# Four-layer graph kernel: Chebyshev result in two PSUM banks, halved last statistics, one tile of the last norm on ScalarE, another order of work

## Chip, cores and metric

The kernel runs on all 8 cores of one Trainium2 chip. Each core has two of the 16 graphs (q = 0 and 1) and works alone: there is no exchange between cores. The metric is the device time of the slowest core in microseconds (us).

## What is computed

Every graph has 512 nodes with 128 features. Four layers follow each other, each of the form x = x + layer(relu(layernorm(x))):

```python
h = relu(layernorm(x)); x = x + L0(h, adj)   # GAT attention, GIN sum over adj, two-matrix perceptron
h = relu(layernorm(x)); x = x + L1(h, adj)   # out = diag(A) h W0 + offdiag(A) h W1 + bias, A a row softmax
h = relu(layernorm(x)); x = x + L2(h, adj)   # Chebyshev basis: relu(h W0 + L h W1 + T2 h W2 + bias), T2 = 2 L L - 1
h = relu(layernorm(x)); x = x + L3(h, adj)   # pair attention: softmax over pairs, out = att (h Wo) + h Ws
return x
```

L = 1 - D^(-1/2) adj D^(-1/2) is the Laplacian. The Chebyshev layer is computed as h(W0 - W2) + L(h W1 + 2 (L h) W2) + bias.

## The kernel before, in words

A graph is held as four node tiles of 128 nodes by 128 features, so one [128, 512] fp32 PSUM bank holds one intermediate result of one graph. Graph q owns three banks, `bank_a[q]`, `bank_b[q]` and `bank_c[q]`; two more (`prep0`, `prep1`) serve the work on the adjacency, which both graphs share. In TensorE rows the operands of a matmul read "result <- streamed, weights" by tile names, and all banks are called `bank`.

Five engines run at once and meet only at semaphores. On each of them the work is a fixed list of named steps, the table `ORDER` ("pool", "act", "dve", "pe"); `.0` and `.1` are the graphs. An engine takes its steps strictly in that order, so a step that waits holds up everything behind it on its engine. The small instructions of VectorE that depend on each other wait on a chain count (`done`, `after`).

A layer norm is spread over engines: `*_stats` (VectorE, one bn_stats per node tile, L794), `*_join` (four bn_aggr, L800), `*_root` (ScalarE's guess of 1/sqrt by Ln and Exp, L397 and L398, and VectorE's three-instruction refinement, L808 to L814), `*_shift` (VectorE, L825, which frees ScalarE) and `*_apply`: of the four tiles VectorE applies the first ones (L831) and ScalarE the last `ACT_APPLIES[k]` (L456). The norms are named s, f, m, n, p; p is that before the last layer.

The places that the change and the prediction touch, in order of time:

- Attention of the first layer. ScalarE: `exp` (L494), `lap_scale` (L443, four scaled copies of adj that only the Laplacian on POOL needs), `gat_out` (L498, L499), `edge_exp` (L420). VectorE: `pick` (L628, input of edge selection), `pick_ends` (L635), `negmax` (L862, frees `exp`), `weigh` (L867), `heads_stats` (L794), `heads_shift` (L906). POOL: `gin_low` (L335). TensorE: `weigh` (L1213), `heads` (L1220), `gin` (L1168 to L1172).
- Perceptron and adjacency of the second layer. TensorE builds `att_t` in `att_0` to `att_3`, and ScalarE copies each out in two halves (L430). Between them stand the perceptron's `mlp_turn` (L1177; ScalarE L507) and `mlp_out` (L1162; VectorE L919).
- Second layer. VectorE's `att_own` (L752) feeds TensorE's `own_spread` (L1145); then `l1_turn`, `off` (L1168 to L1172, with `l1_high` L512 and `l1_low` L932 as its operands), `own` (VectorE L938), `l1_base` (bias L1155, weights L1162), `l1_out`.
- Chebyshev layer. TensorE: `l2_turn`, `lap`, `u_base`, `u`, `l2_base`, `l2_out` (L1285: 32 matmuls on the high parts; L1291: 16 on the low parts). All four node tiles are summed in `bank_a[q]`, and one semaphore, `n_mix`, goes up behind the last of the 48. VectorE's `l2_out` (L963) then adds relu of the bank to x in one instruction of 512 columns, and `l3_stats` follows.
- Last layer. `l3_turn` (TensorE L1177) needs all four applied tiles; then `pair_*`, `l3_early` (L1332), `l3_late` (L1343) and the two output additions of each graph (L1038, L1042).

## Time and profile before

| | us |
|---|---|
| median of 3 runs | 111.47 (110.32 to 112.3) |
| the profiled execution's own time | 109.64 |
| its span on the slowest core (core 4) | 107.9 |
| spans of the eight cores | 105.7 to 107.9 |
| busy, core 4: PE, PEld, DVE, ACT, POOL | 95.4, 70.2, 81.1, 66.4, 25.3 |

The span runs from the first to the last instruction of one core; the profiled execution took 1.7 us more than its longest span. Busy time is no share of a bound here: the matmul rows overlap, and early in the run TensorE is fed with matmuls on ones that compute nothing (L1052). Rows of a timeline are merged, so a row with x4 covers four instructions. The last number in square brackets is the idle time of the engine before the row, and what ended it.

### The profile page before, as it was taken

To read this page: it belongs to the slowest core of one execution; us is meant where nothing else is said; L and a number is where in the kernel's file an instruction comes from. 1 tells how busy PE (TensorE), PEld (TensorE's weight loads), DVE (VectorE), ACT (ScalarE), POOL (GpSimd) and SP (SyncE) were. 2 spreads that over 40 slices of the span, in tenths; PEclk is the share of its full clock that TensorE was granted. 3 is DMA by queue.
4 is the path that set the end of the run, shared out by engine and by line. 5 is a ranking of instruction groups with operands and counts; after the bars stand their busy time and mean duration, and the time that the engine had idled before them with its cause. 6 is when DMAs were issued, how large, how long until landed. Compare 5 with 4: busy or idle time off the path is not lost.

```text
span 107.9 us, 2178 instructions; the slowest of 8 cores (105.7 to 107.9 us)
## 1 busy us (share of the span) xinstructions
PE 95.4 (88%) x717; PEld 70.2 (65%) x717; DVE 81.1 (75%) x368; ACT 66.4 (62%) x165; POOL 25.3 (23%) x32
## 2 busy tenths in 40 slices
PE   4999999999869679999983999799999997899980
PEld 1346768789549426476761567386995994869980
DVE  0476999399999999999578708955755377969980
ACT  3128999999868434579879951372352534689520
POOL 7500000870044173404990095000000000000000
PEclk9999999999999999999998599999999999999999
DMA  2989950000000000000000000000000000000014
GB/s 50 269 245 237 322 216 9 3 0 0 0 0 6 0 0 3 0 0 0 0 0 0 6 0 0 0 0 0 9 0 0 0 6 0 0 3 0 0 49 146
DMA packets 1748, 4.26 MB, mean 39 GB/s; under 512 B 325, under 2 KB 1098, under 8 KB 1482
## 3 DMA queue, kind: packets, MB, share of 16 engines
q1 hardware_dynamic: 1450, 3.94, 12.1%
q10 hardware_dynamic: 288, 0.20, 0.9%
q8 instruction: 5, 0.08, 0.3%
q14 instruction: 5, 0.04, 0.1%
HBM read 3.61 MB, written 0.52 MB: 38 GB/s over the span
## 4 chain that ended last, share of the span: by engine, by line
PE 57%; DVE 20%; ACT 15%; issue 4%; POOL 1%; DVEq 0%; ACTq 0%; POOLq 0%
PE bank L1162 11%; PE bank L1052 7%; PE bank L1168 5%; PE bank L1169 4%; ACT s_t L489 4%; PE bank L1172 4%; PE bank L1332 4%; PE bank L1177 3%; PE bank L1285 3%; ACT scratch L413 2%; ACT s_e L494 2%; DVE g_pt L867 2%; PE bank L1322 2%; PE bank L1155 2%; PE bank L1291 2%
## 5 line engine op out<-in xcount | busy, mean ns | idle before, releaser
L1052 PE MATMUL bank<-ones 128*128 128x512 f16 x37 | 11.9, 474 | 1.6 <-POOL eps_col L302 1.6
L1162 PEld LDWEIGHTS bank<-w,s_e 128*128 128x128 f32 x64 | 8.2, 191 | 1.6 <-ACT s_e L507 0.7
L1052 PEld LDWEIGHTS bank<-ones 128*128 128x128 f16 x37 | 4.2, 119 | 7.2 <-issue 3.6
L1162 PE MATMUL bank<-w,s_e 128*128 128x128 f32 x64 | 8.5, 276 | 0.0
L335 POOL TENSOR_TENSOR gin_t<-adj_t,gin_t 128x1024 f16<-128x1024 f32 x2 | 4.2, 2146 | 15.1 <-ACT gin_t L408 15.1
L1220 PE MATMUL bank<-s_h,g_pt 128*128 128x128 f32 x64 | 7.6, 277 | 0.0
L1220 PEld LDWEIGHTS bank<-s_h,g_pt 128*128 128x128 f32 x64 | 7.3, 192 | 0.1
L354 POOL TENSOR_TENSOR lap_f<-lap_s,deg_row 128x1024 f32<-128x1024 f32 x2 | 5.2, 2634 | 5.6 <-ACT deg_row L447 5.6
L867 DVE TENSOR_TENSOR g_pt<-bank,adj_t 128x512 f32<-128x512 f32 x8 | 4.9, 677 | 1.6 <-PE bank L1213 1.6
L494 ACT ACTIVATE s_e<-s_e,s_s 128x512 f32<-128x512 f32 x8 | 5.7, 728 | 0.5 <-DVE s_s L862 0.5
L1213 PE MATMUL bank<-ident,s_e 128*128 128x128 f32 x32 | 4.9, 282 | 1.1 <-DVE g_pt L867 1.0
L364 POOL TENSOR_TENSOR lap_t<-lap_f,lap_t 128x1024 f16<-128x1024 f32 x2 | 4.2, 2125 | 5.4 <-ACT lap_t L450 5.4
L1213 PEld LDWEIGHTS bank<-ident,s_e 128*128 128x128 f32 x32 | 3.4, 143 | 2.5 <-ACT s_e L494 2.2
L856 DVE CUSTOM_DVE_ANT_0 s_e<-s_t,gat_mask 128x512 f32<-128x512 f32 x8 | 5.0, 683 | 0.0
L1155 PE MATMUL bank<-bias_hl,bias_pick 128*128 128x512 f16 x10 | 3.8, 378 | 1.4 <-ACT s_e L502 0.8
L932 DVE SCALAR_TENSOR_TENSOR s_t<-g_pt,s_t 128x512 f16<-128x512 f32 x2 | 2.4, 1189 | 3.5 <-ACT s_t L512 3.5
L430 ACT ACTIVATE att_t<-bank 128x512 f16<-128x512 f32 x8 | 4.4, 599 | 0.9 <-PE bank L1139 0.9
L489 ACT ACTIVATE s_t<-bank,s_s 128x512 f32<-128x512 f32 x8 | 4.8, 698 | 0.0
L1177 PE MATMUL bank<-ident,g_pt 128*128 128x128 f32 x24 | 4.1, 299 | 0.5 <-ACT g_pt L456 0.5
L794 DVE BATCH_NORM_STATS2 s_stats<-x_all 128x6 f32<-128x128 f32 x8 | 1.7, 280 | 3.6 <-DMA x_all<-x 3.6
L546 ACT ACTIVATE s_t<-s_t,p_s 128x256 f32<-128x256 f32 x8 | 3.9, 494 | 0.0
L1332 PE MATMUL bank<-s_e,s_t 128*128 128x128 f32 x32 | 3.9, 280 | 0.0
(297 smaller groups left out, 272.8 us busy)
## 6 DMA issues: line engine op xcount, KB each, us to landing
adj_n<-adj_rows SPq DMA_DIRECT2D x1, 1024.0 KB, 8.4
adj_t<-adj_cols SPq DMA_DIRECT2D x1, 1024.0 KB, 11.6
w<-weights SPq DMA_DIRECT2D x1, 576.0 KB, 12.3
x_all<-x SPq DMA_DIRECT2D x2, 256.0 KB, 4.0
out<-x_all SPq DMA_DIRECT2D x4, 128.0 KB, 1.9
w<-weights ACTq DMA_DIRECT2D x1, 192.0 KB, 5.2
rows<-vectors SPq DMA_DIRECT2D x1, 192.0 KB, 9.0
cols<-columns ACTq DMA_DIRECT2D x1, 4.0 KB, 3.4
```

The costliest lines, as they stand in the source:

```text
L354: pool.tensor_tensor(lap_f[:, h], lap_s[:, h], deg_row[:].unsqueeze(1).broadcast_to([P, TH, N]), ALU.mult).then_inc(S["lap_made"], 1)
L489: act.activation(s_t[:, q, t], bank_b[q][:], ACT.Prelu, bias=s_s[:, q, 0, t:t + 1], alpha=0.2).then_inc(S["s_lrelu"], 1)
L494: act.activation(s_e[:, q, t], s_e[:, q, t], ACT.Exp, bias=s_s[:, q, 4, t:t + 1], accum_out=s_s[:, q, 5, t:t + 1]).then_inc(S["s_exp"], 1)
L867: dve.tensor_tensor(g_pt[:, q, :, t * P:(t + 1) * P], tiled(weigh_bank[q][t][:]), adj_t[:, :, t * P:(t + 1) * P], ALU.mult).then_inc(S["g_ ...
L1052: pe.matmul(b[:], ones16[:], ones16[:].unsqueeze(1).broadcast_to([P, T, P]), start=True, stop=True)
L1155: pe.matmul(b[:], bias_pick[:, k], bias_hl[:].unsqueeze(1).broadcast_to([P, T, P]), start=True, stop=False)
L1162: ins = pe.matmul(b[:, c], f[:, c], m, start=(first and t == 0), stop=(last and t == T - 1))
L1168: pe.matmul(b[:], h[:, 0, t], m[:, 0, t], start=(t == 0), stop=False)
L1177: ins = pe.transpose(b[:, t * P:(t + 1) * P], src[:, t], ident[:])
L1213: ins = pe.transpose(weigh_bank[q][t][:, j * P:(j + 1) * P], s_e[:, q, t, j * P:(j + 1) * P], ident[:])
L1220: ins = pe.matmul(bank_a[q][:, t * P:(t + 1) * P], g_pt[:, q, j, t * P:(t + 1) * P], s_h1[:, q, j], start=(j == 0), stop=(j == T - 1))
L1332: ins = pe.matmul(bank_b[q][:, c], p_e[:, q, j, c], p_g[:, q, j], start=False, stop=(j == T - 1 and t == TH - 1))
```

## The change

The result of the Chebyshev layer goes to two banks: node tiles 0 and 1 to `bank_a[q]`, tiles 2 and 3 to `bank_c[q]`. The bias matmul becomes two of 256 columns, and `l2_base` has a wait for `n_1`, the copy that empties `bank_c[q]`. `n_mix` now goes up twice per graph, behind the 8th and the 16th matmul of the low part. VectorE's `l2_out` and `l3_stats` are each split into `_a` (tiles 0, 1) and `_b` (tiles 2, 3). Of the last norm ScalarE applies one tile and VectorE three. The table `ORDER` is another one on all four engines.

```diff
-ACT_APPLIES = {"s": 2, "m": 2, "n": 2, "p": 2}
+ACT_APPLIES = {"s": 2, "m": 2, "n": 2, "p": 1}
...
-        l2_join.1 n_root.1 l2_apply.1 u_low.0 l2_shift.1 pair_masks l2_low.1 l2_out.0 l3_stats.0 l3_join.0
+        n_root.1 l2_shift.1 l2_apply.1 u_low.0 l2_out_a.0 l2_out_b.0 l2_low.1 l3_stats_a.0 l3_stats_b.0
...
             def join(q, k):
-                after(f"{k}_stats.{q}")
+                after(f"p_stats_b.{q}" if k == "p" else f"{k}_stats.{q}")
...
-                elif name == "l2_out":
-                    dve.wait_ge(S["n_mix"], q + 1)
-                    done(dve.scalar_tensor_tensor(out=x_all[:, q], in0=tiled(bank_a[q][:]), scalar=0.0,
-                                                  in1=x_all[:, q], op0=ALU.max, op1=ALU.add), f"x3.{q}")
-                elif name == "l3_stats":
-                    after(f"x3.{q}")
-                    halves_of(q, "p", lambda t: x_all[:, q, t])
+                elif name in ("l2_out_a", "l2_out_b"):
+                    h = half_of(name)
+                    b, part = (bank_a, 1) if name == "l2_out_a" else (bank_c, 2)
+                    dve.wait_ge(S["n_mix"], 2 * q + part)
+                    done(dve.scalar_tensor_tensor(out=x_all[:, q, h], in0=tiled(b[q][:])[:, h], scalar=0.0,
+                                                  in1=x_all[:, q, h], op0=ALU.max, op1=ALU.add), f"x3{name[-2:]}.{q}")
+                elif name in ("l3_stats_a", "l3_stats_b"):
+                    h = half_of(name)
+                    after(f"x3{name[-2:]}.{q}")
+                    for t in range(h.start, h.stop):
+                        ins = dve.bn_stats(stats["p"][:, q, t], x_all[:, q, t])
+                    done(ins, f"p_stats{name[-2:]}.{q}")
                 elif name == "l3_join":
+                    after(f"p_stats_a.{q}")
                     join(q, "p")
...
                 elif name == "l2_base":
                     pe.wait_ge(S["n_hT"], q + 1)
-                    add_bias(bank_a[q], B_L2)
-                    by_weight(bank_a[q], n_hT[:, q], w_l2d[:], last=False)
+                    pe.wait_ge(S["n_1"], q + 1)
+                    for b, k in ((bank_a, 0), (bank_c, TH)):
+                        pe.matmul(b[q][:, k * P:(k + TH) * P], bias_pick[:, B_L2],
+                                  bias_hl[:].unsqueeze(1).broadcast_to([P, TH, P]), start=True, stop=False)
+                    for t in range(T):
+                        c = slice(t * P, (t + 1) * P)
+                        pe.matmul((bank_a if t < TH else bank_c)[q][:, c], n_hT[:, q, c], w_l2d[:], start=False,
+                                  stop=False)
                 elif name == "l2_out":
...
-                            ins = pe.matmul(bank_a[q][:, c], lap_t[:, 0, j, c], n_u[:, q, 1, j], start=False,
-                                            stop=(t == T - 1 and j == T - 1))
-                    ins.then_inc(S["n_mix"], 1)
+                            ins = pe.matmul((bank_a if t < TH else bank_c)[q][:, c], lap_t[:, 0, j, c],
+                                            n_u[:, q, 1, j], start=False, stop=(t % TH == TH - 1 and j == T - 1))
+                        if t % TH == TH - 1:
+                            ins.then_inc(S["n_mix"], 1)
```

Three places of the new order follow. The same lines have numbers 1 to 14 higher in the changed kernel (1 on ScalarE).

**First place: ScalarE in the first layer's attention.** `s_t` are the score tiles of graph 1, `lap_s` is `lap_scale`, `s_h` the copy of the projection, `s_e` with `s_s` the exponentials, `edge_w` with `small` is `edge_exp`. Before:

```order
L489 ACTIVATE s_t<-bank,s_s 128x512 x4
L443 ACTIVATE lap_s<-adj_t,small 128x512 x4
L484 ACTIVATE s_h<-bank 128x512
L494 ACTIVATE s_e,s_s<-s_e,s_s 128x512 x4
L405 ACTIVATE gin_eye<-ident,own_share 128x128
L397 ACTIVATE g_rstd<-g_rstd,eps_col 128x4
L398 ACTIVATE g_rstd<-g_rstd 128x4
L437 ACTIVATE gin_t<-gin_diag 128x4x128
L420 ACTIVATE edge_w,small<-edge_w,small 128x128 x4
L422 ACTIVATE small<-small 128x4
```

In the changed kernel, from the same point:

```order
L490 ACTIVATE s_t<-bank,s_s 128x512 x4
L485 ACTIVATE s_h<-bank 128x512
L495 ACTIVATE s_e,s_s<-s_e,s_s 128x512 x4
L406 ACTIVATE gin_eye<-ident,own_share 128x128
L438 ACTIVATE gin_t<-gin_diag 128x4x128
L398 ACTIVATE g_rstd<-g_rstd,eps_col 128x4
L399 ACTIVATE g_rstd<-g_rstd 128x4
L444 ACTIVATE lap_s<-adj_t,small 128x512 x4
L499 ACTIVATE s_e<-s_t 128x512
L500 ACTIVATE g_hg<-s_t 128x512
L421 ACTIVATE edge_w,small<-edge_w,small 128x128 x4
L423 ACTIVATE small<-small 128x4
```

`lap_s` is moved from ahead of the exponentials to behind the first graph's root, and the edge exponentials from ahead of `gat_out.0` (`s_e<-s_t` and `g_hg<-s_t`) to behind it.

**Second place: ScalarE while the adjacency tiles are copied out.** `att_t` are the copies, `s_e<-bank,cols` is the perceptron's `mlp_turn.1`, `m_rstd` the root of graph 0's next norm. Before:

```order
L430 ACTIVATE att_t<-bank 128x512 x2
L507 ACTIVATE s_e<-bank,cols 128x512
L430 ACTIVATE att_t<-bank 128x512 x2
L397 ACTIVATE m_rstd<-m_mv,eps_col 128x4
L398 ACTIVATE m_rstd<-m_rstd 128x4
L430 ACTIVATE att_t<-bank 128x512 x4
```

In the changed kernel:

```order
L431 ACTIVATE att_t<-bank 128x512 x2
L398 ACTIVATE m_rstd<-m_mv,eps_col 128x4
L399 ACTIVATE m_rstd<-m_rstd 128x4
L431 ACTIVATE att_t<-bank 128x512 x2
L508 ACTIVATE s_e<-bank,cols 128x512
L431 ACTIVATE att_t<-bank 128x512 x4
```

`mlp_turn.1` comes after the second pair of copies, not ahead of it; on TensorE `mlp_out.1`, which needs it, stands behind `att_2` and not ahead of it.

**Third place: VectorE at the end of the Chebyshev layer of graph 1.** The rows start with the two additions to x from the two banks. In the changed kernel:

```order
L966 SCALAR_TENSOR_TENSOR x_all<-bank,x_all 128x256 x2
L972 BN_STATS p_stats<-x_all 128x6 x4
L801 BN_AGGR p_mv<-p_stats 128x2 x4
L809 SCALAR_TENSOR_TENSOR p_rstd<-p_mv,p_rstd 128x4
L812 SCALAR_TENSOR_TENSOR p_rstd<-p_rstd 128x4
L815 SCALAR_TENSOR_TENSOR p_rstd<-p_rstd 128x4
L826 SCALAR_TENSOR_TENSOR p_rstd<-p_mv,p_rstd 128x4
L832 TENSOR_SCALAR g_pt<-x_all,p_mv,p_rstd 128x128 x3
```

Before, the first row was one of 512 columns and the last had x2; the statistics and joins between them are as many instructions as before.

## Rows read from the trace of the kernel before

**Rows 1.** spans and mean granted TensorE clocks by core

```profile
core 3: 107.0 us, clock 0.994
...
core 4: 107.9 us, clock 0.984
```

**Rows 2.** page, part 4: the chain that ended last, by engine (core 4)

```profile
PE 57%; DVE 20%; ACT 15%; issue 4%; POOL 1%; DVEq 0%; ACTq 0%; POOLq 0%
```

**Rows 3.** timeline of ACT, core 3, attention: start, us, engine, line, operation, tiles, count, [idle]

```profile
24.64 2.60 ACT L443 ACTIVATE lap_s<-adj_t,small 128x512 f32<-128x512 f32 x4
...
28.90 0.72 ACT L494 ACTIVATE s_e<-s_e,s_s 128x512 f32<-128x512 f32 x1 [1.17 <-DVE s_s L862]
...
37.36 0.63 ACT L498 ACTIVATE s_e<-s_t 128x512 f16<-128x512 f32 x1 [1.52 <-DVE s_t L906]
```

**Rows 4.** timeline of PE, core 3, second layer

```profile
59.72 0.39 PE L1145 MATMUL bank<-own_diag,ones 128*128 128x512 f16 x1 [1.81 <-DVE own_diag L752]
...
68.34 0.38 PE L1155 MATMUL bank<-bias_hl,bias_pick 128*128 128x512 f16 x1
```

**Rows 5.** timeline of PE, core 3, last norm

```profile
86.77 1.06 PE L1291 MATMUL bank<-s_e,lap_t 128*128 128x128 f16 x16
...
92.34 0.63 PE L1177 MATMUL bank<-ident,g_pt 128*128 128x128 f32 x4 [0.47 <-ACT g_pt L456]
```

**Rows 6.** timeline of DVE, core 3, last norm

```profile
87.86 0.69 DVE L963 SCALAR_TENSOR_TENSOR x_all<-bank,x_all 128x512 f32<-128x512 f32 x1 [0.76 <-PE bank L1291]
...
91.21 0.60 DVE L831 TENSOR_SCALAR g_pt<-x_all,p_mv,p_rstd 128x128 f32<-128x128 f32 x2
...
101.71 0.42 DVE L1038 TENSOR_TENSOR x_all<-bank,x_all 128x256 f32<-128x256 f32 x1
```

**Rows 7.** timeline of ACT, core 3, last norm

```profile
91.32 0.88 ACT L456 ACTIVATE g_pt<-x_all,p_rstd 128x128 f32<-128x128 f32 x2 [0.55 <-DVE p_rstd L825]
```

**Rows 8.** timeline of DVE, core 3, attention of the first layer

```profile
19.32 2.76 DVE L628 TENSOR_SCALAR ge<-krow,small 128x128 f32<-128x128 f32 x4
...
27.30 1.13 DVE L635 SCALAR_TENSOR_TENSOR pick_t<-krow,small,ge 128x128 f16<-128x128 f32 x4
...
32.00 2.45 DVE L867 TENSOR_TENSOR g_pt<-bank,adj_t 128x512 f32<-128x512 f32 x4
...
37.24 0.89 DVE L794 BATCH_NORM_STATS2 g_stats<-bank 128x6 f32<-128x128 f32 x4
```

**Rows 9.** timeline of ACT, core 3, perceptron and adjacency tiles

```profile
53.66 0.78 ACT L507 ACTIVATE s_e<-bank,cols 128x512 f32<-128x512 f32 x1
...
54.32 1.09 ACT L430 ACTIVATE att_t<-bank 128x512 f16<-128x512 f32 x2
...
57.51 1.09 ACT L430 ACTIVATE att_t<-bank 128x512 f16<-128x512 f32 x2 [0.29 <-PE bank L1139]
...
63.90 0.62 ACT L512 ACTIVATE s_t<-g_pt 128x512 f16<-128x512 f32 x1
```

**Rows 10.** timeline of DVE, core 3, second layer

```profile
55.69 0.69 DVE L919 SCALAR_TENSOR_TENSOR x_all<-bank,x_all 128x512 f32<-128x512 f32 x1 [1.83 <-PE bank L1162]
...
58.90 0.76 DVE L752 TENSOR_TENSOR own_diag<-att_t,ident 128x512 f16<-128x512 f16 x2
...
67.52 0.68 DVE L938 SCALAR_TENSOR_TENSOR s_t<-bank,att_own 128x512 f32<-128x512 f32 x1
```

**Rows 11.** timeline of POOL, core 3, then the view of line L628 (ns min/median/max)

```profile
19.77 4.34 POOL L335 TENSOR_TENSOR gin_t<-adj_t,gin_t 128x1024 f16<-128x1024 f32 x2 [15.53 <-ACT gin_t L408]
...
L628 DVE TENSOR_SCALAR ge<-krow,small x4: 283/286/2168, 19.3 to 19.9; 128x128 f32<-128x128 f32 x4
```

**Rows 12.** timeline of PE, core 4, own_spread

```profile
58.60 0.49 PE L1145 MATMUL bank<-own_diag,ones 128*128 128x512 f16 x1 [1.80 <-DVE own_diag L752]
```

**Rows 13.** stretches of core 4: PE, PEld, DVE, ACT, POOL busy; clock; DMA; GB/s

```profile
56.60:58.60 2.00, 0.21 (x4) 0.03 (x1) 1.88 (x12) 1.97 (x6) 0.01 (x1) 1.00 0.00 0
58.60:62.10 3.50, 3.50 (x11) 1.90 (x12) 2.56 (x10) 3.16 (x5) 0.07 (x1) 0.52 0.02 5
```

67 lines of the change are left out of this document (34 added, 33 removed).

## The prediction

> **What bounds the kernel now.** I read the spans by core first. Core 4 is the longest with 107.9 us and has the lowest mean clock; core 3 follows with 107.0 us [rows 1]. So I work the sum on core 3, the slowest core without a slow stretch inside the program, and treat core 4 as a case apart. The chain that ended last is TensorE for 57%, VectorE for 20% and ScalarE for 15% [rows 2]: two kinds of stretch, those in which TensorE runs through, and those in which it waits for a norm or a softmax. A reader should see three waiting stretches: the attention of the first layer (24 to 38 us), where ScalarE waits 1.17 us for VectorE ahead of `exp.1` and 1.52 us ahead of `gat_out.0` [rows 3]; the step into the second layer, where TensorE stands 1.81 us ahead of `own_spread` [rows 4]; and the last norm of graph 1, where VectorE's addition waits for the last matmul and `l3_turn.1` then waits for ScalarE's second tile [rows 5, 6]. A gain must come out of one of these and must not be taken back by the next.
>
> **The functional part.** The low part of `l2_out.1` is 16 matmuls that start at 86.77 and release VectorE at 87.86 [rows 5, 6]. Half of them finish about 0.45 us before the rest. Before, one addition of 512 columns took 0.69 us; an addition of 256 columns from a bank takes 0.42 us [rows 6]. The first half now runs beside the last eight matmuls, and only the second half, 0.35 to 0.42 us, follows them. The end of the additions moves from 88.55 to about 88.25, a gain of 0.3 us; the statistics no longer wait for the addition just ahead of them, worth some 0.05. Together 0.35 us. The two bias matmuls stream the same 512 columns, and the new wait for `n_1` stands behind `u`, which waits for it already: nothing.
>
> Beside the row on the halves, 0.42 against 0.69, the Trainium skill (VectorE: DVE Perf Modes, section on the TRN2 errata) says that an instruction pays a fixed cost, so that small tiles pay it more often; the row agrees, two halves being 0.84 us of work. It speaks against the split only where VectorE has no idle time, and by it alone the sum would be 0.15 us worse.
>
> Graph 0's halves stand ahead of `l2_low.1` now. `l2_out_b.0` ends about 0.5 us later than `l2_low.1` would have started, but TensorE first has the eight matmuls of `lap.1` on the high part, 512 columns each: covered.
>
> **One tile on ScalarE.** ScalarE's two tiles took 0.88 us from 91.32 and end at 92.20; VectorE's two took 0.60 us from 91.21, 0.26 us from one start to the next [rows 6, 7]. With three, VectorE ends at 91.21 + 0.60 + 0.26 = 92.07, and ScalarE with one at about 91.8. `l3_turn.1` starts 0.13 us earlier. The price is 0.26 us on VectorE ahead of graph 0's first pair mask. ScalarE is busy with `l3_turn.1` until its exponentials can use that mask, so it is covered; if not, it takes the 0.13 back. Up to here the change gives 0.48 us on the last norm.
>
> **The new order in the attention.** `lap_scale`, 2.60 us from 24.64, leaves the place ahead of `exp.1` [rows 3]. It is not what `exp.1` waited for: that was VectorE's `negmax.1`, and ScalarE stood idle 1.17 us. What counts is what stands on VectorE ahead of `negmax.1`. `pick_ends`, 1.13 us from 27.30, stays there [rows 8]. From its end, 28.43, to `exp.1` at 28.90 lie 0.47 us, in which `late_2` and `column_counts` run; without them about 0.2 are left. `pair_weights` and two more small ones have left the place behind `weigh.0`, another 0.3 (an estimate: three short instructions). Together 0.6 us. So `exp.1` starts at 28.3 and not at 28.90, `weigh.1` at about 31.4 and not 32.00, and `gat_out.0` at about 36.7 instead of 37.36 [rows 3, 8]. `lap_scale` now runs from about 34.0 to 36.5, hidden by a slack of 0.2 us.
>
> Then the gain is spent. The small steps `late_3` to `edge_negmax`, two `recip`s and `late_none` now stand between `heads_shift.0` and `heads_stats.1`. The latter started at 37.24 [rows 8]. Nine instructions of about 0.08 us each, from one start to the next, are 0.75 us (an estimate, after the 0.47 above): 36.6 + 0.75 = 37.35. ScalarE has the four exponentials of `edge_exp` between `gat_out.0` and graph 1's root, which ends near 39.9, when VectorE asks for it. `heads_shift.1` and `gin.1` come as before. I book 0, with ends of -0.65 (all of it kept) and +0.3.
>
> `mlp_base.0` moves into TensorE's wait ahead of `gin.1` and fills it. After `gin.1` TensorE now waits for ScalarE instead: 0.
>
> **The new order around the adjacency tiles.** `mlp_turn.1` was copied at 53.66, ahead of the copies at 54.32 [rows 9]. Now the second copies and the root of graph 0 stand ahead of it, so it comes at about 55.4; `mlp_out.1` on TensorE also stands behind `att_2`. VectorE's addition, at 55.69 [rows 10], then comes at about 57.1, 1.4 us later, and after it the statistics, `l1_apply.0` and `att_own` in a row: 59.2 for the last and not 58.90 [rows 10]. But `l1_turn.0` is now ahead of `own_spread`, so TensorE has four transposes to do while it waits, 0.63 us by the row of the like step [rows 5], about 0.45 of it before the next can start; `off.0` starts at about 60.4, 0.2 us early. Everything queued on ScalarE behind `att_own` (`lap_high`, `l1_apply.1`, the copy of `off.0`) is late: `l1_high.1`, at 63.90 before [rows 9], at about 64.3. VectorE takes `l1_low.1`, `l1_out.0` and `own.1` behind it. `column_none` has left that chain (0.17 back), so `own.1`, at 67.52 [rows 10], moves to about 67.75, and the bias of `l1_base.1` from 68.34 [rows 4] to about 68.5. Loss 0.15 us; ends -0.3 (ScalarE's slips are hidden) and +1.0 (all of the 1.4 less what `l1_turn.0` fills).
>
> **The start.** `pair_weights` goes ahead on TensorE and VectorE's chain to `scores.0` holds it, about +0.15 us, behind which ScalarE's own chain is the later one; two fills fewer ahead of them let `x_turn.0` go earlier, but core 3's `degrees` waits for the adjacency itself. So 0; a core whose adjacency lands early gains up to 0.4.
>
> The four instructions of L628 show a place where much more could go. They take 283 to 286 ns, but the last took 2168 ns, from the moment POOL's `gin_low` began at 19.77 [rows 8, 11]; `pick` as a whole cost 2.76 us. The Trainium skill (SBUF — State Buffer, section on the two separate sides) says that VectorE and GpSimd share one port pair as an exclusive lock, and the loser waits for the whole instruction. By that rule `pick` would be free if it began 0.25 us earlier against POOL. Worked from the rows it starts within 0.1 us of 19.32 as before, since `late_0` has left and `own_share` has come. TensorE's own `weigh.0` would then limit the gain to about 0.5 us.
>
> **Sum, core 3:** -0.35 - 0.13 + 0.15 + 0 = -0.33 us, 107.0 to 106.7. The profiled execution stood 1.7 us over its longest span, which a sum leaves alone. Its own time, 109.64, is below all three runs and 1.8 below their median. I put the difference on the median: 111.47 - 0.33 = 111.1 us. No change, since about 2% (2.2 us) is what a measurement of this kernel can tell from none.
>
> **Rivals.**
>
> A, the second layer is late (slower). The mechanism is the one above: `mlp_out.1` behind `att_2`. It decides once `l1_high.1` slips by more than 0.3 us, for then `own.1` holds TensorE ahead of `l1_base.1`. With the whole 1.4 us passed on, less 0.45 for `l1_turn.0`, less the 0.48 gained at the end: +0.5 us; and if the new idle stretch ahead of `l1_base.1`, 1.5 us then, brings the clock down as below, 2.0 more: 112.0 to 114.0. For it: ScalarE's copies at 54.32 follow `mlp_turn.1` without idle [rows 9]. Against it: `lap_high` has no reader until the third layer. 0.2.
>
> B, the clock stays up. Core 4 granted 1.00 in the stretch in which TensorE was busy for 0.21 of 2.00 us, and 0.52 in the next 3.50 us [rows 13]: half of 2.4 GHz. It led core 3 by 59.72 - 58.60 = 1.12 us there [rows 4, 12] and ended 0.9 behind [rows 1], so the stretch cost about 2.0 us. The median lies 1.8 us above the profile, so in most runs the slowest core may pay it. With `l1_turn.0` ahead and `att_3` behind `mlp_out.1`, TensorE stands still for 1.5 us rather than 1.9. If that is short enough, the runs lose up to 2.0 us beside the 0.33: 109.1 to 110.2. Against it: the idle stretch is still there. 0.2.
>
> C, the gain of the attention is kept: the small instructions find idle time, and `heads_stats.1` starts 0.65 us early; `pick` escapes POOL for another 0.5. 110.0 to 110.5. For it: VectorE's small rows overlap by half. Against it: `gin.1` then finds TensorE on `mlp_base.0`. 0.15.
>
> My forecast has 0.45. Its own range is 110.3 to 111.8. For 8 in 10 over all cases I go from 109.0 (B's end) to 112.4 (A without the clock).
>
> Chances: faster by over 2% (below 109.2) comes from B's lower third and C with B, 0.12. Slower by over 2% (above 113.7) from A with the clock, 0.04. Within 2%, 0.84.
>
> **What would show it.** In the changed kernel on an ordinary core: additions of 0.42 us in pairs, the first one starting before the last matmul; one ScalarE tile and three of VectorE ahead of `l3_turn.1`; `exp.1` 0.6 us earlier but `heads_stats.1` at the same time; VectorE's addition of `mlp_out.1` over 1 us later; TensorE idle 1.3 to 1.6 us ahead of `l1_turn.0` and a wait of 0.2 to 0.5 us ahead of `l1_base.1`. I am wrong if `heads_stats.1` comes 0.5 us early, if `l1_base.1` is late by over 0.5 us, or if `lap_scale` delays `gat_out.0`.

## The result

The changed kernel takes 112.09 us (median of 20 runs, 111.03 to 113.31), the kernel before 110.89 us beside it (20 runs, 109.38 to 114.27). Here and below a ratio compares only the runs of each kernel within 1.5% of its fastest in which no die was slowed by over 1%, so it can differ from the quotient of the medians. It is 1.0127 here, with a 95% interval of 1.0087 to 1.0166: slower by 1.3%, 1.4 us. The forecast was 111.1 us and no change; the time lies inside the range of 109.0 to 112.4, but on the other side of what was booked.

A time is that of the slowest of eight cores, and each run also gives the span and the mean granted clock of each core. So beside the times I use two numbers of every kernel: the median span of the cores whose clock was 0.992 or more ("full-clock span"), and the share of core spans with a clock below 0.987 ("low cores"). The kernel before, over the 97 runs taken beside the experiments: full-clock span 106.4 us, 26% low cores, with a median span of 108.8. The changed kernel: 108.4 us, 53%, 109.7. On a full-clock core it is thus 2.0 us slower, where the medians differ by 1.2 us; the kernel before had a low core in 85 of the 97 runs, which hid part of it. Medians are over all runs.

Spans of the changed kernel's profiled execution (111.03 us); the kernel before has its own in [rows 1]:

```profile
core 3: 108.6 us, clock 1.000
core 4: 108.7 us, clock 0.995
core 5: 109.3 us, clock 0.978
```

The chain that ended last, on core 5, by engine; [rows 2], of core 4 of the kernel before, has TensorE at 57% and VectorE at 20%:

```profile
PE 47%; DVE 27%; ACT 11%; DMA 8%; issue 4%; SPq 1%; ACTq 0%
```

TensorE's share is ten points lower, VectorE's seven higher. The waits of core 3 between 50 and 55 us (engine and line, what it waited for, total, times, longest) say where:

```profile
ACT s_e L478 <- DVE f_rstd L826: 2.5, 1, 2.5
PE bank L1144 <- DVE edge_wt L763: 2.4, 1, 2.4
```

VectorE's timeline of core 3 at that place:

```profile
48.43 1.29 DVE L759 TENSOR_TENSOR late_dhl<-ident,late_w 128x512 f16<-128x512 f16 x2
49.64 0.15 DVE L809 SCALAR_TENSOR_TENSOR f_rstd<-f_mv,f_rstd 128x4 f32<-128x4 f32 x1
50.03 0.16 DVE L815 SCALAR_TENSOR_TENSOR f_rstd<-f_rstd 128x4 f32<-128x4 f32 x1
50.22 2.27 DVE L826 SCALAR_TENSOR_TENSOR f_rstd<-f_mv,f_rstd 128x4 f32<-128x4 f32 x1
52.41 0.68 DVE L763 TENSOR_TENSOR edge_wt<-bank,edge_wt 128x512 f16<-128x512 f32 x1
```

POOL's `lap0` and `lap1` in the view of line L355 (ns min/median/max, first and last start), then in its timeline:

```profile
L355 POOL TENSOR_TENSOR lap_f<-lap_s,deg_row x2: 2337/2349/2361, 50.1 to 52.4; 128x1024 f32<-128x1024 f32 x2
```

```profile
50.13 4.66 POOL L355 TENSOR_TENSOR lap_f<-lap_s,deg_row 128x1024 f32<-128x1024 f32 x2 [6.70 <-ACT deg_row L448]
```

The last step of `f_root.1`, four numbers in each partition, took 0.16 us in the kernel before and takes 2.27 us here, 2.24 to 2.27 on all eight cores. POOL's first `lap0` instruction began 0.09 us ahead of it and ended at 52.47 us, and the step at 52.49. `edge_low` is queued behind it now, and TensorE's `att_0` and ScalarE's `mlp_apply.1` wait for the two:

```profile
52.52 1.51 ACT L478 ACTIVATE s_e<-bank,f_rstd 128x128 f32<-128x128 f32 x4 [2.53 <-DVE f_rstd L826]
53.35 0.38 PE L1144 MATMUL bank<-edge_wt,one_hot 128*128 128x512 f16 x1 [2.37 <-DVE edge_wt L763]
```

And after TensorE's standstill the clock falls on four of the eight cores of this profile (1, 2, 5 and 7), not on core 3. Core 5 in three stretches (busy time of PE, PEld, DVE, ACT and POOL; clock; DMA):

```profile
50.10:52.50 2.40, 0.36 (x1) 0.00 (x0) 2.40 (x2) 0.48 (x2) 2.40 (x2) 1.00 0.00 0
52.80:56.50 3.70, 3.66 (x24) 2.74 (x24) 2.80 (x11) 2.81 (x8) 3.70 (x5) 0.58 0.00 0
56.60:60.00 3.40, 3.22 (x30) 2.28 (x28) 1.10 (x4) 2.48 (x5) 0.08 (x1) 0.97 0.00 0
```

After 2.4 us with TensorE busy for 0.36, the granted clock is 0.58 over the next 3.7 us: for most of them 1.2 and not 2.4 GHz. Core 5 led core 3 by 0.5 us at `heads_shift.0` and ended 0.7 us behind it, so the low clock cost it some 1.2 us.

The attention shows the same mechanism with the opposite sign. `pick`, 2.76 us in [rows 8] and on four cores of the kernel before, 0.87 on its other four, escapes POOL's `gin_low` on all eight cores of the changed kernel; on core 3:

```profile
18.54 0.86 DVE L629 TENSOR_SCALAR ge<-krow,small 128x128 f32<-128x128 f32 x4
19.57 4.24 POOL L336 TENSOR_TENSOR gin_t<-adj_t,gin_t 128x1024 f16<-128x1024 f32 x2 [15.34 <-ACT gin_t L409]
```

The functional part, in the last norm of graph 1 on core 3 (before: [rows 5 to 7]):

```profile
88.39 1.06 PE L1304 MATMUL bank<-s_e,lap_t 128*128 128x128 f16 x16
89.04 0.87 DVE L966 SCALAR_TENSOR_TENSOR x_all<-bank,x_all 128x256 f32<-128x256 f32 x2 [0.58 <-PE bank L1304]
92.51 0.86 DVE L832 TENSOR_SCALAR g_pt<-x_all,p_mv,p_rstd 128x128 f32<-128x128 f32 x3
92.70 0.49 ACT L457 ACTIVATE g_pt<-x_all,p_rstd 128x128 f32<-128x128 f32 x1
93.44 0.64 PE L1184 MATMUL bank<-ident,g_pt 128*128 128x128 f32 x4
```

The first addition starts while the matmuls still run; the second ends 1.52 us after the first of the 16 matmuls, where the single one ended 1.78 us after it. Three tiles are VectorE's, and from `lap.1` to `l3_turn.1` it takes 12.38 us where it took 12.90.

One table holds the rest. It gives the start of a step, in us from the start of `scores.0` on ScalarE, on the earliest of the eight cores of the profiled execution, which no low clock and no early accident has met. So on the side of the kernel before it shows a core whose `pick` had escaped POOL, unlike core 3.

| step | before | after | func_only | pool_wait | best_3 |
|---|---|---|---|---|---|
| exp.1 | 13.73 | 13.10 | 13.73 | 13.05 | 13.09 |
| heads_shift.1 | 25.82 | 25.62 | 25.83 | 25.56 | 25.69 |
| gin.1 | 27.77 | 27.95 | 27.78 | 27.90 | 27.63 |
| edge_turn | 32.74 | 33.29 | 32.75 | 33.22 | 32.61 |
| att_0 | 36.87 | 39.08 | 36.89 | 36.93 | 36.75 |
| mlp_out.1, addition | 40.51 | 44.26 | 40.53 | 42.64 | 40.38 |
| off.0 | 45.40 | 47.58 | 45.41 | 45.90 | 45.45 |
| own.1 | 52.31 | 54.83 | 52.33 | 53.19 | 52.76 |
| l3_turn.1 | 77.15 | 79.15 | 76.62 | 77.51 | 77.04 |

### The profile page after: what moved, and what is told of

It is laid out like the page before. It is cut to its first block, busy times and chain, and to the rows that moved or that the text cites. A ratio compares the mean times of both kernels' runs of the same rounds, so it can differ in the third digit from the quotient of the medians.

```text
span 109.3 us, 2188 instructions; the slowest of 8 cores (108.4 to 109.3 us)
## 1 busy us (share of the span) xinstructions
PE 94.3 (86%) x719; PEld 70.2 (64%) x719; DVE 83.7 (77%) x372; ACT 65.8 (60%) x163; POOL 25.2 (23%) x32
## 4 chain that ended last, share of the span: by engine, by line
PE 47%; DVE 27%; ACT 11%; DMA 8%; issue 4%; SPq 1%; ACTq 0%
PE bank L1169 10%; DMA adj_n<-adj_rows 8%; PE bank L1346 3%; PE bank L1227 3%; PE bank L1298 3%; PE bank L1175 3%; PE bank L1184 2%; PE bank L1179 2%; PE bank L1176 2%; DVE edge L601 2%; ACT s_e L495 2%; DVE f_rstd L826 2%; DVE g_pt L868 2%; PE bank L1315 2%; PE bank L1336 2%
## 5 line engine op out<-in xcount | busy, mean ns | idle before, releaser
L1059 PE MATMUL bank<-ones 128*128 128x512 f16 x37 | 11.1, 442 | 1.6 <-POOL eps_col L303 1.6
L365 POOL TENSOR_TENSOR lap_t<-lap_f,lap_t 128x1024 f16<-128x1024 f32 x2 | 4.7, 2364 | 8.7 <-ACT lap_t L451 8.7
L355 POOL TENSOR_TENSOR lap_f<-lap_s,deg_row 128x1024 f32<-128x1024 f32 x2 | 4.7, 2352 | 6.7 <-ACT deg_row L448 6.7
L1144 PE MATMUL bank<-edge_wt,one_hot 128*128 128x512 f16 x8 | 3.7, 463 | 2.5 <-DVE edge_wt L763 2.4
L1162 PE MATMUL bank<-bias_hl,bias_pick 128*128 128x512 f16 x8 | 3.0, 380 | 2.1 <-ACT s_e L503 1.6
L478 ACT ACTIVATE s_e<-bank,f_rstd 128x128 f32<-128x128 f32 x8 | 3.0, 462 | 2.5 <-DVE f_rstd L826 2.5
L1175 PE MATMUL bank<-gin_t,s_e 128*128 128x512 f16 x8 | 3.0, 378 | 1.2 <-ACT s_e L499 1.2
```

Of the source, the lines that this page charges most:

```text
L355: pool.tensor_tensor(lap_f[:, h], lap_s[:, h], deg_row[:].unsqueeze(1).broadcast_to([P, TH, N]), ALU.mult).then_inc(S["lap_made"], 1)
L365: pool.tensor_tensor(lap_t[:, 1, h], lap_f[:, h], lap_t[:, 0, h], ALU.subtract).then_inc(S["lap_low"], 1)
L1059: pe.matmul(b[:], ones16[:], ones16[:].unsqueeze(1).broadcast_to([P, T, P]), start=True, stop=True)
L1175: pe.matmul(b[:], h[:, 0, t], m[:, 0, t], start=(t == 0), stop=False)
```

## The experiments

The kernel before ran beside each group and took 111.07 us (first group, up to `front_new`), 110.64 (up to `best_1`), 110.50 (up to `best_3`), 110.92 (up to `fill_moved`) and 110.60 (last).

| run | median us | ratio [95%] | full-clock span | low cores |
|---|---|---|---|---|
| deg_late | 112.02 | 0.992 [0.984, 1.001] | 107.7 | 18% |
| lap_split | 109.20 | 0.982 [0.971, 0.993] | 106.7 | 3% |
| func_only | 110.71 | 0.993 [0.986, 0.999] | 105.9 | 28% |
| front_new | 112.49 | 1.014 [1.004, 1.023] | 108.2 | 45% |
| fill_before | 109.97 | 0.995 [0.990, 1.001] | 107.0 | 2% |
| fill_after | 113.26 | 1.014 [1.001, 1.026] | 108.4 | 9% |
| gin_split | 111.09 | 1.010 [1.002, 1.019] | 106.5 | 31% |
| best_1 | 112.22 | 1.015 [1.009, 1.021] | 108.7 | 9% |
| turn_first | 111.32 | none | 106.5 | 22% |
| pool_wait | 110.83 | none | 106.8 | 41% |
| best_2 | 111.35 | 1.007 [1.003, 1.011] | 106.4 | 57% |
| best_3 | 110.72 | 1.002 [0.998, 1.006] | 106.0 | 51% |
| tail_old | 110.90 | 1.013 [1.007, 1.020] | 107.0 | 23% |
| fill_3 | 109.69 | 1.002 [0.998, 1.005] | 106.7 | 9% |
| fill_moved | 110.70 | 1.006 [1.000, 1.012] | 106.1 | 21% |
| fill_wide | 108.81 | 0.991 [0.987, 0.996] | 105.8 | 1% |
| pool_wait_2 | 111.08 | none | 106.7 | 40% |

Four to twelve runs each; where there is no ratio there were too few. The full-clock span of the kernel before was 106.2 to 106.4 us in four of the groups and 106.7 in that of `tail_old`, `fill_3` and `fill_moved`.

### POOL's lock: deg_late, lap_split, front_new, pool_wait

```diff
 act:  ... f_root.1 edge_high
-      deg_row mlp_apply.1 att_0
+      mlp_apply.1 deg_row att_0
```

> The changed kernel with one move: on ScalarE, deg_row (the copy that releases POOL's lap0) goes behind mlp_apply.1. In the changed kernel POOL starts lap0 at 50.13 on core 3 and VectorE's last step of f_root.1 (128x4, 0.16 us elsewhere) starts at 50.22 and ends at 52.49, with the end of POOL's first instruction. Theory P (VectorE waits for POOL's running instruction): here f_root.1 ends near 50.4, the scaled copies of mlp_apply.1 start at about 50.5 and not at 52.52, att_0 at about 51.2 and not at 53.35, and the kernel is 1.5 to 2.2 us faster than the changed one, so 0.1 to 1.0 us faster than the kernel before; POOL's lap0, now from about 52.1, may hold the steps of m_root.0 instead, at no cost as VectorE had 0.9 us idle behind them. Theory O (the loss is the order of edge_low, mlp_turn.1 and mlp_out.1 alone): the last step of f_root.1 stays at 2.2 us or the time stays within 0.5 us of the changed kernel.

Measured on core 3: `mlp_apply.1` at 50.21 us, as expected, and `att_0` at 52.36, 0.8 us earlier against `scores.0` and not 2.1, as it now waits 1.60 us for `deg_row`, whose bank it needs. Full-clock spans fell by 0.7 us. `f_root.1` is free, which is theory P's mark, but the cure brought a wait of its own, and the 1.5 to 2.2 us expected did not come: the median, 112.02 us, is that of the changed kernel. Most of its runs had a core of 109 us and more with a low clock; in the profile that is core 2, which was late from the start (`scores.0` at 17.4 us against 13.3 to 14.1 on the others).

```diff
-pool.tensor_tensor(lap_f[:, h], lap_s[:, h], deg_row[...], ALU.mult).then_inc(...)
+for t in range(h.start, h.stop):
+    for c in (slice(0, N // 2), slice(N // 2, N)):
+        ins = pool.tensor_tensor(lap_f[:, t, c], lap_s[:, t, c], deg_row[:, c], ALU.mult)
```

> The changed kernel, with POOL's two multiplications of lap0 and lap1 (128x1024, 2.33 us each) cut into eight of 128x256. Theory P: VectorE's last step of f_root.1 waits for one short instruction only, 0.4 to 0.7 us instead of 2.27; TensorE's idle time ahead of att_0 falls from 2.37 to about 0.8 us, and the time by 1.2 to 1.8 us. POOL's eight pieces take 4.8 to 5.4 us together where the two took 4.66. Theory O: the step still takes about 2.2 us, whatever POOL's instructions are, and the time stays within 0.5 us of the changed kernel.

The same step of VectorE, and POOL's pieces, on core 3:

```profile
50.58 0.63 DVE L828 SCALAR_TENSOR_TENSOR f_rstd<-f_mv,f_rstd 128x4 f32<-128x4 f32 x1
50.48 5.51 POOL L357 TENSOR_TENSOR lap_f<-lap_s,deg_row 128x256 f32<-128x256 f32 x8 [6.68 <-ACT deg_row L450]
```

The same step takes 0.63 us when POOL's instruction is a quarter as wide, and 2.27 when it is whole: VectorE waits for the instruction that runs, to its end. I call this wait POOL's lock. The full-clock span fell from 108.4 to 106.7 us. This shows the size: 1.7 us with every order left as it was, in four runs. The median, 109.20 us, is low for a second reason: only 1 of the 32 core spans had a low clock, which stays unexplained.

The Trainium skill (SBUF — State Buffer, section on the two separate sides) names two kinds of VectorE operation that need the pair of ports shared with GpSimd: those in a mode with two ports, and those with two inputs in SBUF; whoever starts first keeps it for the whole instruction. The trace agrees for the second kind with 2.27, 0.63 and, below, 2.83 us, and the additions that read a bank (0.68 us at 53.01, inside POOL's second instruction) did not wait.

```diff
 dve:  ... mlp_join.1
-      late_w_low late_diag f_root.1 mlp_shift.1 edge_low mlp_out.0 ...
+      edge_low f_root.1 late_w_low mlp_shift.1 late_diag mlp_out.0 ...
```

(and the old order of ScalarE and TensorE between the same places)

> The changed kernel, with the order of the kernel before on ScalarE, VectorE and TensorE from mlp_join.1 to own_spread (edge_low ahead of f_root.1, late_diag behind it, mlp_turn.1's copy ahead of att_1's, own_spread ahead of l1_turn.0); the new order of the attention and the functional part stay. Theory P with the gain of the attention kept: shift.1 0.9 to 1.1 us earlier than in the kernel before as in the changed kernel, f_root.1 done before POOL begins lap0, and from there on the old distances, with 0.5 us from the last norm: 1.2 to 1.6 us faster than the kernel before, if no new collision comes, and 2.5 to 3 us faster than the changed kernel. Theory O: the same. If a step of f_root.1 or m_root still takes over 1 us, POOL has found another place and up to 2 us of it are lost.

It was not 1.2 us faster than the kernel before but 1.4% slower. All steps of `f_root.1` are clean, and `late_diag` behind them is not, in the view of its line on core 3 and in POOL's:

```profile
L759 DVE TENSOR_TENSOR late_dhl<-ident,late_w x2: 684/1758/2833, 49.8 to 50.4; 128x512 f16<-128x512 f16 x2
L355 POOL TENSOR_TENSOR lap_f<-lap_s,deg_row x2: 2369/2586/2803, 50.3 to 52.7; 128x1024 f32<-128x1024 f32 x2
```

In the kernel before, on core 3:

```profile
L758 DVE TENSOR_TENSOR late_dhl<-ident,late_w x2: 684/684/685, 50.6 to 51.2; 128x512 f16<-128x512 f16 x2
L354 POOL TENSOR_TENSOR lap_f<-lap_s,deg_row x2: 2353/2636/2918, 51.1 to 54.0; 128x1024 f32<-128x1024 f32 x2
```

There `lap0` began at 51.15 us, within 0.01 us of the second instruction of `late_diag`; that one was not held, and POOL's took 2.92 us instead of 2.35: POOL waited. Here POOL is about 0.1 us ahead of the second one, and VectorE waits. The kernel before stood that close to the same loss.

```diff
 elif name in ("lap0", "lap1"):
     pool.wait_ge(S["deg_row"], 1)
+    pool.wait_ge(S["e_low"], 1)
```

> The changed kernel, with one wait more on POOL: lap0 starts when VectorE has done edge_low, which stands behind f_root.1. Nothing else is touched: deg_row is copied as early as in the changed kernel, so no bank is held longer. Theory P (f_root.1 was late because VectorE waited for POOL's lap0): its last step takes 0.16 us and not 2.27, edge_low ends about 2.1 us earlier, att_0 starts at about 51.2 and not at 53.35 on core 3, POOL's lap0 at about 51.1; the full-clock spans go from 108.4 to 106.3 to 107.0 us, the low clocks ahead of att_0 vanish, and the time is 1.8 to 2.8 us below the changed kernel's, ratio to the kernel before 0.98 to 0.995. POOL may then hold m_root.0's steps, with 0.9 us of slack behind them. Theory O (the order alone): ratio stays at 1.008 to 1.017.

> The run pool_wait again, in more rounds, as it had four times and no ratio: the changed kernel with POOL's lap0 behind edge_low. Full-clock spans of 106.8 us (the changed kernel had 108.4), a quarter to a half of the core spans low, median 110.5 to 111.0 us, so 1.1 to 1.6 us below the changed kernel's 112.09 and within 0.3% of the kernel before. Were its first four runs lucky: 111.5 or more.

`f_root.1` and `edge_low` are free of it on core 3, `att_0` starts with 0.28 us of idle time instead of 2.37, and the lock takes another step:

```profile
50.77 0.16 DVE L827 SCALAR_TENSOR_TENSOR f_rstd<-f_mv,f_rstd 128x4 f32<-128x4 f32 x1
50.85 0.68 DVE L764 TENSOR_TENSOR edge_wt<-bank,edge_wt 128x512 f16<-128x512 f32 x1
54.11 2.28 DVE L810 SCALAR_TENSOR_TENSOR m_rstd<-m_mv,m_rstd 128x4 f32<-128x4 f32 x1 [0.66 <-ACT m_rstd L400]
```

Over ten runs the two give a median of 111.04 us, full-clock span 106.7, 40% low cores. That is 1.05 us below the changed kernel, where 1.8 to 2.8 were expected of `pool_wait` (`pool_wait_2`, expected at 110.5 to 111.0 us, took 111.08); the low clocks did not go, and in the traces they now come behind the 1.83 us in which TensorE stands ahead of `l1_turn.0`. By the table, `att_0` comes 2.15 us earlier than in the changed kernel and `own.1` only 1.64 us: the wait in `m_root.0` takes 0.51 back. From `att_0` to `own.1` it takes 16.26 us here, 15.75 in the changed kernel and on all eight cores of `lap_split`, and 15.44 in the kernel before and `func_only`. So of the 0.86 us left against `func_only` at `own.1`, 0.51 are the wait in `m_root.0`, which the changed kernel has not, and 0.31 are the new order of the adjacency tiles.

### The parts: func_only, gin_split, tail_old

```diff
-ACT_APPLIES = {"s": 2, "m": 2, "n": 2, "p": 2}
+ACT_APPLIES = {"s": 2, "m": 2, "n": 2, "p": 1}
-... l2_out.1 l3_stats.1 ...
+... l2_out_a.1 l2_out_b.1 l3_stats_a.1 l3_stats_b.1 ...
```

(with the code of the two banks; every other name stays in the old order)

> The kernel before in its own order, with only the functional part of the change: the Chebyshev result in two banks, the sums and the next statistics in pairs, and one ScalarE tile of the last norm instead of two. By the prediction's steps 0.48 us faster than the kernel before on each core (0.35 and 0.13); in the two traces the way from lap.1 to l3_turn.1 is 12.38 against 12.90 us. Theory F (this part is sound and the loss is all in the new order): ratio 0.993 to 0.998. Rival G (the halves cost more elsewhere, or the first norm shift is overtaken by graph 0's chain): ratio 1.000 or more.

`l3_turn.1` comes 0.53 us earlier and nothing ahead of `lap.1` moves; the ratio of 0.993 has an interval just below 1. Theory F holds: this part is worth the 0.5 us that the prediction gave it. `best_3` shows what the new attention gains beyond it without `mlp_base.0` ahead of `gin.1`: 0.14 us at `edge_turn`.

```diff
-pool.tensor_tensor(gin_t[:, 1, h], adj_t[:, h], gin_t[:, 0, h], ALU.subtract).then_inc(...)
+for t in range(h.start, h.stop):
+    for c in (slice(0, N // 2), slice(N // 2, N)):
+        ins = pool.tensor_tensor(gin_t[:, 1, t, c], adj_t[:, t, c], gin_t[:, 0, t, c], ALU.subtract)
```

> The kernel before, with POOL's two subtractions of gin_low (128x1024, 2.17 us each) cut into eight of 128x256. Theory P (VectorE waits for POOL's running instruction): the last of the four instructions of pick, 2.17 us before, takes 0.3 to 0.8 us, and pick 1.2 to 1.5 instead of 2.76; weigh.0 on VectorE is then held by TensorE and starts 0.4 to 0.9 us earlier, and the whole attention with it: shift.1 0.4 to 1.0 us earlier against scores.0, and the spans of cores with a full clock 0.3 to 0.9 us shorter. Ratio 0.992 to 0.997. Theory O: pick keeps its 2.17 us and nothing moves.

`pick` took 0.87 us on six cores and 1.29 on two, but POOL's eight pieces took 5.08 us instead of 4.34, and on core 3 a piece of `scores.1` (L858, 0.68 us elsewhere) fell among them with 1.22 us. `heads_shift.1` came 26.37 to 26.54 us after `scores.0`, no earlier than in the kernel before (25.83 to 26.51). Cutting POOL's work moves the meetings as well as shortening them; the expected gain did not come.

```diff
-l3_out_a.0 late_low.0 late_low.1 l3_out_a.1 l3_out_b.0 l3_out_b.1
+late_low.0 l3_out_a.0 late_low.1 l3_out_a.1 l3_out_b.0 l3_out_b.1
```

(on `pool_wait`, with TensorE's late matmuls in the order of the kernel before as well)

> The run pool_wait with one part more undone: the end of the program in the order of the kernel before (late_low.0 ahead of l3_out_a.0, l3_out_a.1 behind late_low.1 with TensorE's late matmuls in graph order). In the traces, from the end of the last addition to the end of the span lie 2.45 us in the old order and 2.75 to 2.85 in the new one, where the store of l3_out_a.1 is issued 0.03 us before that end and not 0.34. Theory T (SyncE's issues queue up behind a late first half): the last issue starts 0.13 us and not 0.45 us behind the last addition, and the full-clock spans are 0.3 us below pool_wait's 106.9. With pool_wait the changed kernel's full-clock span of 108.4 then comes to 106.6 by undoing the two. Ratio to the kernel before 0.995 to 1.005. Rival: the last addition itself is later by as much: spans as pool_wait.

Inconclusive. SyncE's third store did start 0.44 us ahead of the last addition's end, but on seven of eight cores it took 0.86 to 1.12 us instead of 0.43, and the full-clock span was 107.0 us, 0.3 above the kernel before in the same group. What held it is the subject of the last group. What stands are the traces: from the last addition to the end of the span the old order takes about 2.45 us where nothing holds a store, the new one at least 2.75 (3.09 to 3.30 in the changed kernel), with its last three issues in a row. On core 3 of the changed kernel:

```profile
104.84 0.34 SPq L285 DMA_DIRECT2D out<-x_all  x1
105.23 0.43 SPq L283 DMA_DIRECT2D out<-x_all  x1
105.70 0.45 SPq L285 DMA_DIRECT2D out<-x_all  x1
```

### TensorE's clock: turn_first, fill_before, fill_after, best_1 to best_3

```diff
-att_2 att_3 own_spread l1_turn.0 off.0
+att_2 att_3 l1_turn.0 own_spread off.0
```

> The kernel before, with one move on TensorE: l1_turn.0 ahead of own_spread. Rival B of the prediction by itself: ScalarE's tile of l1_apply.0 ends at 59.39 on core 3 and own_diag at 59.66, so TensorE's idle time, 1.81 us ahead of own_spread, becomes about 1.5 us. Theory K (a shorter idle stretch keeps the clock up, as the 1.58 us of the run lap_split did): the share of cores below a mean clock of 0.987, about a quarter in the kernel before, falls to under 5%, spans of the others unchanged within 0.2 us, and the time is 0.5 to 1.2 us shorter, ratio 0.989 to 0.996. Theory O: as many low cores, ratio 0.998 to 1.002.

Idle 1.59 us ahead of `l1_turn.0` on core 3 and still 22% low cores. This is rival B as the prediction put it. In these four runs 0.2 us less of standstill did not buy it.

```diff
+elif name == "fill_mid":          # behind att_3
+    warm_up(6, bank_c[1])
```

> The kernel before, with six matmuls on ones (128x512, 0.22 us apart, into a bank that nobody reads) behind att_3 on TensorE, where it stands 1.81 us ahead of own_spread. Nothing else moves, and they end before own_diag does. In the runs of the kernel before, the cores whose mean granted clock is 0.992 or more have a median span of 106.3 us, those below 0.987 one of 108.7, and nearly every run has such a core. Theory K (that idle time brings the clock down on some core of nearly every run): hardly a core below 0.987 is left, spans of the others unchanged within 0.2 us, the longest of eight about 107.0 instead of 108.9, and the time 1.5 to 2.0 us shorter (ratio 0.982 to 0.987). Rival (the clock falls whatever TensorE does there): as many low cores, ratio 0.998 to 1.002.

Low cores went from 26% (22% in the same group) to 2% and the median from 110.64 to 109.97 us, so the standstill does bring the clock down. But the full-clock spans rose by 0.6 us, and a third of the gain expected was left.

```diff
+elif name == "fill_mid":          # behind mlp_base.1, in the changed kernel
+    warm_up(9, bank_c[0])
```

> The changed kernel, with nine such matmuls on ones (1.94 us) behind mlp_base.1, in the 2.37 us in which TensorE waits ahead of att_0. It parts the two costs of POOL's lock: lateness stays, the clock's part goes. In the changed kernel's profile the cores 1, 2, 5 and 7 have half the clock from about 54 to 57 us, the others not, and the last output addition starts 0.4 to 0.8 us later on cores 1, 2 and 5 than on core 3. Theory K: no low core is left there, spans stay near 108.5 us on all cores, and the time goes down by 0.3 to 0.9 us. If only the lateness counted: no difference. If the fills delayed att_0: slower.

Low cores fell from 53% to 9%, the full-clock span stayed at 108.4 us: lateness and clock are two costs. The time is not shown to be better (111.07 us at best, against 111.03), as three of its four runs had one core that was late with a clock of 0.970 or 0.985, of 112.7 us in the profile. There that core was late from the start: its `scores.0` began at 19.0 us, those of the others at 13.4 to 14.7.

```diff
 front_new
+lap0 and lap1 in eight pieces, as in lap_split
+fill_mid behind att_3, as in fill_before
```

> The kernel of the run front_new (functional part, new order of the attention, old order of the second layer), with lap0 and lap1 cut into eight of 128x256 and the six matmuls on ones behind att_3. Theory P: late_diag, whose second half took 2.83 us there, takes at most 1.3 us more than its 1.28 in all; shift.1 as early as in front_new; no low clock ahead of own_spread. From the kernel before: 106.3 less 1.0 (attention), less 0.4 (functional part), plus 0.3 to 0.6 (short waits for POOL) gives 105.2 to 105.6 us on a core with full clock, and a time of 107.2 to 108.2 us, ratio 0.97 to 0.98. Should VectorE meet POOL in several of its eight pieces, up to 1.5 us come back.

Missed: 108.7 us. `late_diag` took 1.82 us as expected, but POOL's pieces ran into `m_root.0` with `lap_eye` (1.19 us for a step of 0.16), and the last stores were late on five cores, up to 2.4 us for one issue.

```diff
 func_only
-att_3 own_spread l1_turn.0
+att_3 l1_turn.0 own_spread
+pool.wait_ge(S["late_w"], 1)      # ahead of lap0
```

> The kernel before in its own order, with the functional part, l1_turn.0 ahead of own_spread, and POOL's lap0 waiting for late_diag (it began 0.05 us ahead of its second half). Expected: full-clock spans as in the run func_only, 105.9 us, plus up to 0.3 where lap_eye now meets the root of m; the low clocks gone by theory K: longest core near 106.7, time 108.2 to 108.9 us, ratio 0.976 to 0.985. Without theory K: 0.990 to 0.995, as func_only.

```diff
 best_2
-act, dve: old order up to mlp_apply.0 and heads_shift.1
+act, dve: new order up to mlp_apply.0 and heads_shift.1
+pe: new order up to gin.0
```

> best_2 with the new order of the attention on VectorE and ScalarE up to heads_shift.1 and mlp_apply.0, and TensorE's new start, but mlp_base.0 behind gin.1. VectorE's pick is then done before POOL begins gin_low, as in the changed kernel (0.86 us and not 2.76, on the half of the cores where it met POOL, worth 0.65 us there), and shift.1 comes 25.6 to 26.0 us after scores.0 and not 25.8 to 26.5. Expected: spans 0.2 to 0.6 us below best_2 and a ratio of 0.973 to 0.982. If the small steps between heads_shift.0 and heads_stats.1 and the later copies of graph 1 take it back: as best_2 within 0.2%.

Both missed by the same step. POOL's wait for `late_diag` pushes `lap0` and `lap_eye` on to the root of m, and TensorE stands 1.94 and 1.87 us ahead of `l1_turn.0`: over half of the cores low. Across the runs the share mostly goes with the longest idle time on core 3 between `att_0` and `off.0`: under 0.5 us 1 to 2%, 1.16 us 9%, 1.8 us 23 to 41%, 1.9 us 51 and 57% (`fill_moved`, which lost its clock elsewhere, is left out). The two kernels that stand 2.3 and 2.4 us ahead of `att_0`, `front_new` and the changed one, have 45 and 53%. Between 1.2 and 1.8 us there is no order: 9% at 1.34 us (`best_1`), 3% and 9% at 1.58 (`lap_split`, `fill_after`), 22% at 1.59 (`turn_first`), 18% at 1.69 (`deg_late`). Several of these have only four runs, a core that was late from the start counts among the low ones, and the difference stays unexplained.

### The last stores: fill_3, fill_moved, fill_wide

```diff
 func_only, behind att_3
+    warm_up(3, bank_c[1])
```

> The run func_only with three matmuls on ones behind att_3 (0.65 of the 1.81 us in which TensorE stands there). Theory K: the clock stays up as in fill_before, since what is left of the idle time is 1.2 us: under 5% of core spans with a mean clock below 0.987, where func_only had 16% and the kernel before 25%. Theory L (the last stores wait for an instruction load on queue q8, which fill_before's twelve more instructions on TensorE brought to 102 to 104 us on all eight cores): with six more the load may come there too, and then spans are 0.5 to 1.0 us above func_only's 106.0; if it doesn't, they stay at 106.0 and the time is 107.8 to 108.8 us, ratio 0.975 to 0.985. With the load: 0.985 to 0.992.

```diff
 func_only, behind att_3
+    warm_up(4, bank_c[1])
-WARM_UP = (11, 6)
+WARM_UP = (9, 4)
```

> The run func_only with four matmuls on ones behind att_3, and four fewer at the start (nine and four where there were eleven and six), so TensorE has as many instructions ahead of its last stretch as in func_only. Theory K: low clocks under 5%. Theory L: the end of the program as in func_only, from the last addition to the end of the span 2.45 to 3.0 us, spans 106.0 us, time 107.8 to 108.6 us, ratio 0.974 to 0.983. Rival: the start needs its matmuls, and a low clock there costs more than it saves: spans above 106.5.

```diff
 func_only, behind heads.1, gin.0 and att_3
+    warm_up(4, bank_c[0])
+    warm_up(3, bank_c[0])
+    warm_up(7, bank_c[1])
```

> The run func_only with fourteen matmuls on ones in TensorE's waits: four ahead of gin.0 (0.98 us idle), three ahead of mlp_in.0 (0.78 us), seven behind att_3 (1.81 us). Theory K: low clocks under 5% of core spans, as in fill_before. Theory L: with fourteen more instructions ahead of it the last instruction load on queue q8, at 103 us in fill_3 and at 106 to 109 in func_only and fill_moved, comes at 101 to 102 us, where it delays at most the first store of graph 0, which has 1.3 us until the next; from the last addition to the end of the span 2.45 to 2.7 us, full-clock spans 106.0 us, time 107.8 to 108.8 us, ratio of the medians 0.973 to 0.982. If the load stays at 103: tails of 3 to 3.8 us, spans 106.7 and a time of 109.5 as in fill_3.

`fill_3` had 9% low cores where under 5% were expected, full-clock spans of 106.7 us as forecast for the case that the load comes, and a median of 109.69 us against 110.92 for the kernel before. `fill_moved` had 21% and not under 5%, and 110.70 us where 107.8 to 108.6 were expected: missed.

In `fill_3`, the DMA queues from 102 to 105 us (packets, MB, share), first two lines for core 3, the last, which is all there is, for core 4:

```profile
q1 hardware_dynamic: 418, 0.38, 37.7%
q8 instruction: 1, 0.02, 1.9%
...
q1 hardware_dynamic: 576, 0.52, 53.0%
```

And SyncE's last issue on core 3 and on core 4:

```profile
103.59 1.36 SPq L285 DMA_DIRECT2D out<-x_all  x1
...
103.49 0.45 SPq L285 DMA_DIRECT2D out<-x_all  x1
```

Core 3 has an instruction load of 0.02 MB on queue q8 in that stretch and an issue of 1.36 us; core 4 has no load, and 0.45 us. Core 6 has the load at 102.1 us and no long issue. In `fill_before` all eight cores had the load between 102 and 105 us and all had an issue of 0.64 to 1.96 us. In `fill_moved`, with as many matmuls ahead of the end as `func_only`, it came at 107 us or later on all eight and every issue was 0.45 us at most; in `func_only` itself three cores had it between 101.8 and 104.7 us and an issue of 0.67 to 0.91. This is where `fill_before`'s 0.6 us are: from the last addition to the end of the span it takes 3.3 us in the mean of its cores and 2.7 in the kernel before. That the load is what holds an issue is not shown: in `lap_split` all eight cores had one between 101.5 and 103.5 us, and no issue of a store was over 0.46 us. `fill_moved` met its rival instead: with four matmuls fewer at the start, three cores lost the clock at 9 to 20 us, and none behind `att_3`. Core 3 has

```profile
12.00:14.00 2.00, 1.13 (x4) 0.30 (x3) 1.94 (x8) 1.94 (x8) 0.00 (x0) 1.00 0.73 196
16.00:18.00 2.00, 2.00 (x10) 1.43 (x9) 2.00 (x7) 1.31 (x4) 0.00 (x0) 0.55 0.74 302
```

`fill_wide` adds fourteen in three waits. Its median is 108.81 us against 110.60 for the kernel before (quotient 0.984, ratio 0.991), 1% low cores, full-clock span 105.8: it is the fastest of all, beats both kernels, and lies at the upper end of the 107.8 to 108.8 us expected. In its profile the load comes at 101.6 and 101.8 us on two cores and at 106.7 to 107.9 on five, and one core in eight has a held store (0.88 us), one of those two. That most stores are left alone is seen; that the load does so by moving to 101 us, as expected, is seen on one core only.

The Trainium skill (Runtime: NRT & Kernel Launch, section on instruction fetch mechanics) says that an engine's own queue fetches blocks of 16 KB and that crossing into one is mostly hidden. The trace agrees on the size (0.02 MB). If it is the load that holds an issue, the trace does not agree on the hiding at the end of the program: 0.9 us more for the issue of `fill_3`, up to 1.5 in `fill_before`. That the load is TensorE's is only inferred from its moving with TensorE's instructions.

## Why the prediction was wrong

**The functional part** (0.35 us) and **one tile on ScalarE** (0.13) were right as a sum: 0.48 us booked, 0.53 in `func_only` and 0.52 in the changed kernel. Of these the additions gave 0.26 (0.30 booked).

**The step that failed is the sum's silence on the stretch between the attention and the adjacency tiles.** The prediction has `gin.1` as before and goes on to the copies of `att_t`; no term stands for what lies between, ahead of `att_0`. That step came 2.21 us late. 2.15 us of it go when POOL's `lap0` is made to wait (`pool_wait`), and 1.63 when it is cut (`lap_split`): they are VectorE's wait for POOL in `f_root.1`, with `edge_low` moved behind it. No term, no rival and no sentence has it. The trace had shown the mechanism [rows 8, 11] and the text priced it for `pick`, but didn't ask which instructions of VectorE the new order sets beside POOL's other long ones.

**The adjacency tiles**, booked at 0.15 us with ends of -0.3 and +1.0, cost 0.31 us: from `att_0` to `own.1` it takes 15.75 us and took 15.44. The mechanism was the one described. The addition of `mlp_out.1`, forecast 1.4 us late, came 1.5 us later against `att_0` (5.18 us behind it and not 3.64), and TensorE waited for `own.1` ahead of `l1_base.1`, 0.27 us where 0.2 to 0.5 were forecast (L1162 is the bias of `l1_base.1`, L939 `own.1`):

```profile
69.91 0.38 PE L1162 MATMUL bank<-bias_hl,bias_pick 128*128 128x512 f16 x1 [0.27 <-DVE s_t L939]
```

The text's mark, `l1_base.1` late by over 0.5 us, is met, but what made it so lies ahead of `att_0`. Rival A's mechanism, priced at 1.4 less 0.45 us, is worth the same 0.31.

**The attention.** On core 3, on which the sum was worked, `exp.1` was to be 0.6 us earlier and is 1.31 earlier (14.41 us after `scores.0`, now 13.10). `pick` was to start within 0.1 us of its old place and started 0.55 us earlier against `scores.0`; so it escaped POOL, as the paragraph on L628 said it might. On a core where it had escaped before, `exp.1` is 0.63 us earlier, as booked. The booked 0 behind it holds on such cores: `heads_stats.1` started 22.07 us after `scores.0` there and starts at 22.23 at the earliest, so the small steps did spend the gain, and `heads_shift.1` is 0.2 us earlier. On core 3, which had been held, `heads_stats.1` came 0.52 us early (22.23 us and 22.75), so the text's own mark of an error is met. Over the eight cores it started at 22.07 to 22.74 us before and at 22.23 to 22.94 now: of rival C the escape of `pick` came and the kept gain did not. `lap_scale` delayed nothing: ScalarE still waited 0.17 us for VectorE ahead of `gat_out.0`.

**`mlp_base.0`, booked at 0**, costs 0.38 us between `heads_shift.1` and `gin.1` in the table: `gin.1` stands behind it. `mlp_turn.0` ahead of `edge_turn` adds 0.37. Neither reaches `att_0`: in `pool_wait` it comes 0.06 us later than in the kernel before.

**Rival A's time**, 112.0 to 114.0 us, holds the result, but that is luck, as the cause is another one: TensorE's new standstill lies ahead of `att_0` and not of `l1_base.1`, and in the profile the clock falls there; 53% of the core spans were low.

**Rival B.** TensorE idled 1.59 us ahead of `l1_turn.0`, inside the 1.3 to 1.6 forecast. Whether that keeps the clock up stays open: 22% low cores in `turn_first`, 3% in `lap_split`, in four runs each. The clock is worth having: of the 1.8 us between the medians of `fill_wide` and the kernel before, only 0.5 are the functional part's.

**The end of the program** had no term. Its order in the changed kernel takes some 0.3 us in the stores, by the traces; the run that was to show it (`tail_old`) did not.

**The start** was booked at 0, with up to 0.4 us on a core whose adjacency lands early. In the two profiles `scores.0` began at 12.76 to 14.40 us on the eight cores and at 13.90 to 14.58 before. Counted from there, the earliest core is late by 2.5 us at `own.1`, by 2.0 at `l3_turn.1` and by 2.6 at the end of its span; the earlier start gives part of it back, and the median of the full-clock spans is 2.0 us longer.

## What to carry to other kernels

Put the long POOL instructions and VectorE's list on one time axis and ask of every VectorE step with two SBUF inputs, and of one like `pick`'s with a single input, which was held for 2.17 us in [rows 11], whether it starts inside one: a step of 0.16 us costs up to POOL's whole instruction, and a shift of 0.1 us decides it. Cut such an instruction, or move it beside VectorE work that reads banks, and look at where the lock lands next. And read the slowest core's clock in every run: a median can hide part of a full-clock core's loss, here 0.8 of 2.0 us, behind a clock that another core had lost already.

## What the runs showed of the hardware

- A VectorE step of 128x4 took 2.27 us, in place of 0.16, beside a POOL instruction of 2.34 us and 0.63 beside pieces of it, and a 128x512 f16 product 2.83 us in place of 0.68. Begun within 0.01 us of such a product, POOL's instruction was the one that waited, and took 2.92 us in place of 2.35.
- After standing idle for 1.8 us TensorE had half of its clock on 23 to 41% of the cores, and in the kernel before, one of these, the low cores' median span was 2.4 us over that of those at full clock (1.3 us in the changed kernel, after 2.4 us of standing idle). With matmuls on ones in the gap 1 to 2% were left.
- An instruction load of 0.02 MB among the last stores went with issues of 0.6 to 2.4 us instead of 0.45 on most cores, though not on all. Its moment moved with the number of TensorE's matmuls; a rule for it was not found.
